# Seven groups of tiles in another order: a DLRM tower with a compressed interaction network on 8 cores

**Profile.** The page is one execution under the profiler, slowest core; times in us unless marked ns, Lnnn a source line. Parts: engine busy times, 40 slices in busy tenths (PEclk is TensorE's granted clock), DMA queues, the critical chain, the costliest instruction groups (busy, mean ns, idle before and its releaser), DMA issues.

```text
span 195.3 us, 2930 instructions; the slowest of 8 cores (187.0 to 195.3 us)
## 1 busy us (share of the span) xinstructions
PE 172.7 (88%) x808; PEld 139.1 (71%) x808; DVE 140.4 (72%) x410; ACT 126.6 (65%) x428; POOL 127.6 (65%) x135
## 2 busy tenths in 40 slices
PE   0055599499999979999999999999999999989995
PEld 0065498387777758777777777887777887868994
DVE  1152576797989779888797976899996988895002
ACT  2032667458786668976678785979776999971012
POOL 2778248598686838884888889988776737590000
PEclk9999589799999999999999999999999999999999
DMA  6867062028101399811540001710000000000000
GB/s 148 192 185 242 20 155 72 10 33 248 45 2 27 60 271 358 337 34 28 167 135 0 5 3 28 250 48 0 0 0 0 5 0 0 2 0 0 3 0 0
DMA packets 7419, 15.21 MB, mean 78 GB/s; under 512 B 2722, under 2 KB 5077, under 8 KB 7276
## 3 DMA queue, kind: packets, MB, share of 16 engines
q1 hardware_dynamic: 5722, 14.04, 23.4%
q0 software_dynamic: 1408, 0.34, 2.6%
q10 hardware_dynamic: 274, 0.66, 1.2%
HBM read 14.46 MB, written 0.57 MB: 77 GB/s over the span
## 4 chain that ended last, share of the span: by engine, by line
PE 81%; issue 5%; POOL 4%; DMA 4%; DVE 4%; ACT 1%; POOLq 0%; DVEq 0%
PE t_ps L573 18%; PE t_ps L575 18%; PE t_ps L574 17%; PE x_ps L585 11%; PE sh_ps L655 4%; PE p_ps L610 4%; POOL act_part L375 3%; DMA emb<-table,idx 2%; PE sh_ps L599 1%; DMA ids_sb<-ids_f 1%; POOL emb L365 1%; PE t_ps L641 1%; PE t_ps L677 1%; DVE x_lo L765 1%; DVE dve_part L809 1%
## 5 line engine op out<-in xcount | busy, mean ns | idle before, releaser
L473 ACT ACTIVATE act_part<-t_ps,x_t 128x128 f32<-128x128 f32 x320 | 91.9, 376 | 31.8 <-PE t_ps L575 29.4
L809 DVE SCALAR_TENSOR_TENSOR dve_part<-t_ps,x_t,dve_part 128x128 f32<-128x128 f32 x272 | 77.0, 342 | 17.3 <-PE t_ps L575 15.6
L573 PE MATMUL t_ps<-w_hi,x_hi 128*128 128x512 f32 (+1 forms) x160 | 75.9, 474 | 8.1 <-DVE x_lo L765 6.8
L375 POOL TENSOR_TENSOR act_part<-act_part 128x256 f32<-128x256 f32 (+1 forms) x67 | 65.7, 981 | 23.0 <-DVE act_part L820 8.5
L574 PE MATMUL t_ps<-w_lo,x_hi 128*128 128x512 f32 (+1 forms) x160 | 63.3, 396 | 0.0
L575 PE MATMUL t_ps<-w_hi,x_lo 128*128 128x512 f32 (+1 forms) x160 | 63.3, 395 | 0.0
L365 POOL DMA_INDIRECT emb<-table,idx x44 | 47.6, 1081 | 21.1 <-issue 8.7
L573 PEld LDWEIGHTS t_ps<-w_hi,x_hi 128*128 128x128 f32 x160 | 30.6, 191 | 18.4 <-issue 5.6
L574 PEld LDWEIGHTS t_ps<-w_lo,x_hi 128*128 128x128 f32 x160 | 30.8, 193 | 9.0
L575 PEld LDWEIGHTS t_ps<-w_hi,x_lo 128*128 128x128 f32 x160 | 30.7, 192 | 6.7
L585 PE MATMUL x_ps<-pair,w_sum 117*128 117x384 f32 (+2 forms) x98 | 30.6, 416 | 0.0
(11 more groups left out here) (68 smaller groups left out, 111.0 us busy)
## 6 DMA issues: line engine op xcount, KB each, us to landing
x_shift<-x_dram SPq DMA_DIRECT2D x4, 877.5 KB
w_sb<-L_rec_w SPq DMA_DIRECT2D x1, 2496.0 KB
p_sb<-L_rec_w SPq DMA_DIRECT2D x3, 512.0 KB
x_shift<-x_dram SPq DMA_DIRECT2D x4, 351.0 KB
wt_sb<-W_top SPq DMA_DIRECT2D x2, 512.0 KB
w_raw<-w0ab SPq DMA_DIRECT2D x1, 819.0 KB
emb<-table,idx POOLq DMA_INDIRECT x44
x_rep<-x_dram SPq DMA_DIRECT2D x4, 175.5 KB
```

What stands on the lines that cost most here:

```text
L375: pool.tensor_tensor(u[:, to:to + count, :], u[:, to:to + count, :], u[:, of:of + count, :], ALU.add).then_inc(s_sum, 1)
L473: ins = act.activation(act_part[:, tile % 2, PER * ACT_CHUNKS.index(c) + w, :], t_ps[:, (CHUNKS * tile + c) % BANKS, w * MAPS:(w + 1) * MAPS],
L573: pe.matmul(dst, hi, w1_hi[:, cols], start=True, stop=False)
L809: dve.scalar_tensor_tensor(out=acc, in0=src, scalar=x0, in1=other, op0=ALU.mult, op1=ALU.add).then_inc(s_acc, 1)
```

**Old kernel.**

| what | value |
|---|---|
| time, median of 3 runs | 199.38 us (196.5 to 200.29) |
| the profiled execution's own time | 197.55 us |
| its span on the slowest core (core 1) | 195.3 us |
| spans of the eight cores | 190.1, 195.3, 189.0, 189.1, 187.6, 187.0, 189.6, 188.4 us |
| TensorE busy on core 1 | 172.7 us (88%) |
| VectorE, ScalarE, GpSimd busy on core 1 | 140.4, 126.6, 127.6 us |
| the chain that ended last | TensorE 81%, issue 5%, GpSimd 4%, DMA 4%, VectorE 4% |

**Computes.**

```python
F0, CIN_SIZES, D = 39, [128, 128, 128], 16
e = jnp.stack([tbl_f[ids[:, f]] for f in range(39)], axis=1)      # (1024, 39, 16)
x0 = xk = e
for idx, s in enumerate(CIN_SIZES):
    w = weights[idx].reshape(F0, fk, s)
    out = jnp.einsum('bid,bjd,ijs->bsd', x0, xk, w) + biases[idx][None, :, None]
    outs.append(out)
    xk = out
z = jnp.sum(jnp.concatenate(outs[1:], axis=1), axis=-1)           # (1024, 256)
h = jnp.concatenate([z, dense_ctx], axis=1)
h = jnp.maximum(h @ W_top1 + b_top1, 0.0)                         # (272, 512)
h = jnp.maximum(h @ W_top2 + b_top2, 0.0)                         # (512, 256)
y = h @ W_top3                                                    # (256, 1)
```

**Change tried.** The groups become 1, 2, 1, 3, 3, 3 and 3 tiles, so the second group that TensorE moves has two tiles (256 columns per matmul instead of 128). Its move is cut in two parts, behind chunks 2 and 4 of tile 0. The first piece of w1 goes on SyncE's queue behind the arrival of w0, and the four others behind the first gathered rows. At the start ScalarE and VectorE handle the first rows and products ahead of the splits of w1. The first twelve gathers stay in a train; two gathers that stood inside tile 0 go to the first two tiles' sums.

```diff
-GROUP_TILES = (1, 1, 2, 3, 3, 3, 3)
+GROUP_TILES = (1, 2, 1, 3, 3, 3, 3)
...
-GATHER_EARLY = GATHER_0[4] + 2
-GATHER_TILE = (3, 3, 3, 3, 2, 3, 3, 2)
+GATHER_EARLY = GATHER_0[4]
+GATHER_TILE = (4, 4, 3, 3, 2, 3, 3, 2)
...
-FIRST_LAYER_SLOTS = (None, None, (-2, 2, 3), (1, 2, 5), (4, 3, 5), (0, 3, 6), (0, 3, 6))
+FIRST_LAYER_SLOTS = (None, None, (0, 2, 2), (-7, 2, 3), (5, 3, 5), (0, 3, 6), (0, 3, 6))
...
-            self.pair, self.mm = [1, 1, 2], [4, 5, 6]
+            self.pair, self.mm = [2, 2, 4, 4], [3, 4, 6, 7]
...
-        self.turn = max(self.pair[-1] + 4, 4) if g == 1 else max(host + 2, self.pair[0] + 3)
+        self.turn = max(self.pair[-1] + 4, self.mm[-1] + 1) if g == 1 else max(host + 2, self.pair[0] + 3)
...
-            bank, at = ((t_ps[0:ROWS, q, :], 0) if g == 0 else (p_ps[0:ROWS, :], a) if e <= PER else
-                        (sh_ps[0:ROWS, :], 0))
-            return bank[:, at * PART:(at + e - a) * PART]
+            bank = t_ps[0:ROWS, q, :] if g == 0 else (p_ps, sh_ps)[q % 2][0:ROWS, :]
+            return bank[:, 0:(e - a) * GROUP_TILES[g] * PART]
...
-            sp.wait_ge(s_w0sum, 1)
-            load_w1(sp, 1)
+            sp.wait_ge(s_w0, 16)
+            load_w1(sp, 0)
             sp.wait_ge(s_emb[0], 16 * GATHER_C[0])
-            for c in range(2, CHUNKS // 2):
+            for c in range(1, CHUNKS // 2):
                 load_w1(sp, c)
...
             act.dma_start(sel[:, :], select).then_inc(s_sel, 16)
-            load_w1(act, 0)
+            block_out(0)
+            rep_out(0)
             w1_high(0)
             w1_high(1)
-            block_out(0)
-            rep_out(0)
-            w1_high(2)
-            w1_high(3)
             act.wait_ge(s_const, 16 * 5)
             x1_high(0)
             x0t_out(0)
-            block_out(1)
+            w1_high(2)
+            w1_high(3)
             w1_high(4)
             w1_high(5)
+            block_out(1)
...
-            def move(g):
+            def move(g, parts):
...
-                for q in (None,) + tuple(range(len(STEPS[g]))):
+                n = GROUP_TILES[g] * PART
+                for q in parts:
+                    if g and q and q > 1:
+                        pe.wait_ge(s_pair, STEP_0[g] + q - 1)
...
-                    for n, at in enumerate(starts):
-                        ins = pe.matmul(dst[:, n * PART:(n + 1) * PART], sel[:, at:at + ROWS], emb_first[:, g, :],
+                    for k, at in enumerate(starts):
+                        ins = pe.matmul(dst[:, k * n:(k + 1) * n], sel[:, at:at + ROWS], emb_first[:, g, 0:n],
                                         start=True, stop=True)
...
-                    if at == 1:
-                        move(1)
+                    if at == 2:
+                        move(1, (None, 0, 1))
+                    if at == 4:
+                        move(1, (2, 3))
...
             blocks_out(0)
+            for q in range(len(STEPS[0])):
+                pair_product(0, q)
             w1_low(0)
             w1_low(1)
-            for q in range(len(STEPS[0])):
-                pair_product(0, q)
-            w1_low(2)
             dve.wait_ge(s_const, 16 * 5)
             x1_low(0)
+            w1_low(2)
             w1_low(3)
+            w1_low(4)
             blocks_out(1)
-            w1_low(4)
             w1_low(5)
```

More of the change, by code:

```diff
@@ L172, in cin_kernel @@
         sel = sb("sel", [ROWS, SEL_COLS + SHIFTS])
-        emb_first = sb("emb_first", [ROWS, MOVED, PART])
+        emb_first = sb("emb_first", [ROWS, MOVED, PART * max(GROUP_TILES[:MOVED])])
         warm = sb("warm", [PART, 512], mybir.dt.bfloat16)
@@ L263, in moved_bank, with first_columns @@
             if q is None:
-                return top_ps[0:ROWS, 0:PART]
+                return top_ps[0:ROWS, 0:GROUP_TILES[g] * PART]
             a, e = STEPS[g][q]
-            bank, at = ((t_ps[0:ROWS, q, :], 0) if g == 0 else (p_ps[0:ROWS, :], a) if e <= PER else
-                        (sh_ps[0:ROWS, :], 0))
-            return bank[:, at * PART:(at + e - a) * PART]
+            bank = t_ps[0:ROWS, q, :] if g == 0 else (p_ps, sh_ps)[q % 2][0:ROWS, :]
+            return bank[:, 0:(e - a) * GROUP_TILES[g] * PART]
         def moved_count(g, q):
             before = sum(len(STEPS[h]) + 1 for h in range(g))
[L273 to L278, removed]
+            return before + 2 + q
+        def first_columns(g, r):
+            start = sum(GATHER_B[g][:r]) * DIM
+            return slice(start, start + GATHER_B[g][r] * DIM)
         def gathered(g, r):
@@ L425, in block_out @@
                     act.wait_ge(s_sel, 16)
-                act.activation(emb_first[:, g, first_columns(r)], gathered(g, r), ACT.Copy,
+                act.activation(emb_first[:, g, first_columns(g, r)], gathered(g, r), ACT.Copy,
                                scale=sel[:, SEL_COLS + r:SEL_COLS + r + 1]).then_inc(s_first[g], 1)
             def rep_out(g):
-                act.wait_ge(s_moved, moved_count(g, 0) - (1 if g == 0 else 2))
-                act.activation(x0_rep[g][:, 0:PART], moved_bank(g, None), ACT.Copy).then_inc(s_rep, 1)
+                act.wait_ge(s_moved, moved_count(g, 0) - 1)
+                act.activation(x0_rep[g][:, 0:GROUP_TILES[g] * PART], moved_bank(g, None), ACT.Copy).then_inc(s_rep, 1)
             def x0t_out(g):
@@ L688, in _ @@
             keep_warm(WARM, p_ps[:, :])
-            move(0)
+            move(0, (None,) + tuple(range(len(STEPS[0]))))
             for q in range(len(STEPS[0])):
@@ L740, in blocks_out @@
                 for r in range(SHIFTS - 1):
-                    dve.tensor_scalar(emb_first[:, g, first_columns(r)], gathered(g, r),
+                    dve.tensor_scalar(emb_first[:, g, first_columns(g, r)], gathered(g, r),
                                       sel[:, SEL_COLS + r:SEL_COLS + r + 1], None, op0=ALU.mult).then_inc(s_first[g], 1)
```

**After the run.** Run time went up by 0.98%.

| what | before | after |
|---|---|---|
| ratio of the times, undisturbed executions | 1 | 1.0098 (95% interval 1.0070 to 1.0127) |
| median of all 42 executions of each | 199.10 us | 198.29 us |
| the profiled execution's own time, longest span | 197.55, 195.3 us | 198.48, 196.3 us |
| core 5: first chunk, tile 0, span | 19.1, 10.8, 187.0 us | 17.2, 18.6, 192.6 us |

The two medians stand the other way round than the ratio, because the ratio leaves out executions in which the cores of one die ran longer than those of the other, and the kernel before has many more of these, so that the sign of the small difference hangs on which executions are compared. By the ratio the change is slower by 1.0%, some 1.9 us, and no core is quick any more. View of the changed kernel: spans and clocks by core.

The account below looks back on a forecast made before the run. In the first 50 us, TensorE bounds once the first chunk has begun, before that the chain of gathered rows, move, products and first layer. Terms: +1.7 +0.4 -0.8 -0.5 = +0.8 us; predicted 199.8 us, range 196.5 to 202.5 us.

Parts of the forecast that it names:

- The move of 256 columns: On TensorE: moving 256 columns instead of 128 (1.7 us before) costs about 1.7 us more, all on the path.
- Waiting for the products: In tile 0: products of 256 columns follow close behind the move, adding 0.4 us of waiting.
- the way to a worse result: Tile 0: second group late, TensorE idles some 2 us, half clock for 6 us costs 2.6 us more; about 204.5 us.
- The earlier start: At the start: first w1 piece held back, gathered rows land 0.5 to 1 us sooner; -0.8 us in the sum.
- Fewer stalls by the smaller load: Smaller, later load by way of DRAM may ease stalls like that before core 1's first x_hi (4.36 us idle); -0.5 us.

**Why the range held, and which terms were wrong.**

**The main cause.** The second group of two tiles makes tile 0 on an undisturbed core 7.8 us longer (10.8 to 18.6 us on core 5), and the fifth group's first layer, begun one chunk later, adds a wait of 1.2 us on every core. Making the new groups with their slots, but with the old start, gave a tile 0 of 18.2 us and a time 1.6% above the kernel before (interval 0.8 to 2.4%), so the groups, not the loads, are the cost. With a number of the fifth group's schedule put back, the kernel took 196.50 us beside 197.57 us for the changed one: 1.1 us of the loss is that slot alone. The measured loss is 1.0%, some 1.9 us.

**The move of 256 columns, forecast +1.7 us: right.** The old move took 1.7 us. The new one takes 2.06 us for its first five matmuls and 1.3 us for the other three at full clock, 3.4 us together.

**Waiting for the products, forecast +0.4 us: far too small.** This is the step that failed. On core 5 TensorE waited 0.64 us for nine gathers where six had been enough, and 2.01 us for the first product. Two things make the product late. The change put the first layer's first step one chunk behind the first part of the move, where three chunks had stood between: before, these took 2.2 us (22.21 to 24.40) and hid the copy of x_rep and the product; now one chunk of 1.05 us does. And ScalarE scaled chunk 0 only at 20.02 us although it was ready near 18.2, because splits of w1 kept it busy until 18.8 and the copy of the gathered rows, next in its queue, waited for them until 19.66; everything behind slipped, x_rep to 24.02. The Trainium skill, page "PSUM — Partial Sum Buffer", section "Engine vs sequencer instructions", says that ScalarE's queue is strictly first in, first out; the trace agrees. On core 6, where nothing waited for gathered rows in tile 0, the product was still 1.60 us late, so the missing chunks seem to weigh more than the rows; no run put that step back.

Behind the wait the granted clock fell: it averages 0.54 from 25.3 to 28.3 us, so for most of that stretch it was the lower of its two levels, 1.2 instead of 2.4 GHz. With x_rep copied one chunk earlier the two waits together were as long (1.23 and 1.35 us), the clock stayed at 1.00, and tile 0 took 16.9 us, 1.7 less. That puts the clock's price at some 1.6 us, the difference of the two tiles without their waits. I had named this chain only as the way to a worse result (2 us idle, 2.6 us of half clock), and it happened on four of the eight cores (0, 4, 5 and 7).

**The parts of tile 0.** Waits 2.6, half clock 1.6, move 1.7, and 1.8 for the first layer and the chunks between its steps (10.6 instead of 8.8 us in the trace at full clock, of which the seven steps of 256 columns instead of 128 are 1.0) make 7.7 us, against 7.8 measured. The first layer's share is only moved: tiles 1 to 3 got 1.4 us shorter.

**The fifth group's slot: overlooked.** I read the schedule table in the diff and gave it no term. Starting one chunk later put the group's last first-layer step in front of the last chunk of tile 6, so x_hi and x_lo had nothing to hide behind, and TensorE waited 1.2 us on every core.

**The earlier start, forecast -0.8 us: too small on quiet cores, nothing on the others.** Core 5 started its first chunk at 17.2 us instead of 19.1; VectorE had its gathered rows at 9.40 us instead of 11.19, with w1 held back. With the new start alone, cores 5 and 7 reached spans of 186.3 and 186.2 us, yet the kernel took 198.58 us beside 196.43 for the kernel before, as three other cores stood at 193.7 to 195.9.

**Fewer stalls by the smaller load, forecast -0.5 us: not at the place named.** TensorE's first layer was held back on core 1 of the kernel before until x_hi at 20.52 us, and after the change on cores 1 and 3 until 22.05 and 21.91. With three w1 pieces held back, core 1 still waited until 21.66 us while it moved at most 15 GB/s. What makes these waits, called holds here, stays open. One thing goes with them in all eight traces: the cores of the die that has them lack about a fifth of their recorded semaphore updates (1,995 to 2,038 for each core, against 2,618 to 2,623 on the other die, in the changed kernel). So the recording itself is a suspect. The Trainium skill, page "NOTIFIC — the notification-queue block", section "Overflow: three behaviours, one of which stalls the engine", says that a full record queue can stall the engine that writes to it; no run here shows whether that happened.

**Why the sum still came near.** The terms give about +5.6 us on a quiet core (187.0 to 192.6 us), but the time is that of the slowest core, which is usually a held one. Core 1, the slowest before (195.3 us), had a hold and then ran its tile 0 at a mean clock of 0.83 and tiles 1 to 3 at 0.96. Core 3, the slowest after (196.3 us), had a longer hold but lost less clock behind it (0.91 and 1.00), and its wait for the first product was only 0.6 us, with none for the gathers, since those had long landed. So tiles 0 to 3 were 1.5 us shorter there (48.9 to 47.4 us), the first chunk 1.4 us later, and the 1.0 us in tiles 4 to 6, the fifth group's slot, is what is left. This is read from one trace of each kernel; no run isolates it. It was luck that errors of opposite sign saved the forecast of 199.8 us: too little waiting and no slot term on one side, and no thought of which core sets the time on the other. Its sum does not quite give that figure either, as 199.38 and 0.8 make 200.2. The median of all executions, 198.29 us, lies inside the range, but it fell by 0.8 us where a rise of 0.8 was forecast, and the range took in all three times measured before.

**What to carry to other kernels.**

When a group grows, ask what comes with it besides the work: it needs more rows before it can start, its results need more time before they can be used, and an in-order engine that waits delays everything queued behind. Here three chunks between the move and its first use hid that time, and one chunk did not. Look in every line of a schedule table for the last step before a boundary; one chunk later cost 1.2 us here on every core. And read a gain on the cores that set the time: 1.9 us at the start of a quiet core were real and did not lower the time.

**What was not expected of the hardware.**

TensorE's matmul records can end microseconds before what waits for them starts: on core 3 the records of the first layer end at 16.8 us and its reader starts at 21.9. Such a hold came on cores 0 to 3 in six of the traces and on cores 4 to 7 in the two from another chip, in every kernel here. A wait of 2.0 us was followed by a fall of the granted clock on one core (0.54 over the next 3 us), and on another, after the same 2.01 us, by none (1.00); one of 1.35 us left it at 1.00. The length of that one wait does not decide it.
